# ScalarE rounds the weight matrix to the fp4 grid as sizes and scaled signs, VectorE joins them, and all queues get other orders

**Trace summary.** How to read it: one execution, slowest core, us unless ns; L and a number is a source line. 1 busy time by engine, 2 the same in 40 slices (tenths; PEclk the granted TensorE clock), 3 DMA queues, 4 the chain that set the end, 5 groups by cost and what they waited for, 6 DMA issues and landing times.

```text
span 1025.6 us, 16546 instructions
## 1 busy us (share of the span) xinstructions
PE 923.1 (90%) x4272; PEld 764.0 (74%) x4272; DVE 804.1 (78%) x1319; ACT 560.6 (55%) x1101; POOL 721.5 (70%) x580
## 2 busy tenths in 40 slices
PE   2876899989998999989998999989998999898964
PEld 2664778878886888878887888878887888686643
DVE  7989777787959686887868696878778795988873
ACT  3133554466545564556555664655446655558984
POOL 5234866678686777678677868677667868777984
PEclk9887999989999999999998999989998999999997
DMA  6104565266625554256615553456525662566401
GB/s 191 60 21 135 149 153 132 52 154 156 152 59 144 140 139 123 61 159 164 150 39 155 152 139 87 111 144 157 131 54 153 156 150 58 145 189 162 104 31 51
DMA packets 153577, 124.61 MB, mean 121 GB/s; under 512 B 33616, under 2 KB 132176, under 8 KB 153552
## 3 DMA queue, kind: packets, MB, share of 16 engines
q1 hardware_dynamic: 153552, 124.33, 47.0%
HBM read 45.48 MB, written 3.28 MB: 48 GB/s over the span
## 4 chain that ended last, share of the span: by engine, by line
PE 73%; DVE 12%; POOL 4%; SPq 3%; issue 3%; DMA 2%; ACT 1%; DVEq 0%; POOLq 0%; ACTq 0%
PE ps_s L605 25%; PE ps_r L657 14%; PE ps_s L628 6%; PE ps_s L630 6%; PE ps_s L629 6%; PE ps_o L642 5%; PE ps_o L644 5%; PE ps_o L643 5%; SPq L488 3%; POOL pT L917 1%; DVE kT_lo L1058 1%; DVE qT_lo L1058 1%; DVE rope_b L1046 1%; DVE rope_b L1047 1%; DVE prob L1074 1%
## 5 line engine op out<-in xcount | busy, mean ns | idle before, releaser
L917 POOL TENSOR_TENSOR pT<-pT,pT_hi 128x512 fp32r<-128x512 f32 x288 | 381.5, 1342 | 139.7 <-ACT pT_hi L792 139.5
L782 ACT ACTIVATE prob<-ps_s,neg_max 128x128 f32<-128x128 f32 (+7 forms) x256 | 188.2, 740 | 157.0 <-DVE neg_max L1069 132.0
L792 ACT CAST pT_hi<-pT 128x512 fp32r<-128x512 f32 x288 | 172.3, 618 | 101.7 <-PE ps_o L644 73.2
L1069 DVE CUSTOM_DVE_ANT_0 ps_s<-ps_s,mask_b 128x128 f32<-128x128 f32 (+7 forms) x256 | 190.2, 768 | 47.9 <-PE ps_s L630 46.4
L1074 DVE STREAM_TRANSPOSE prob<-prob 128x768 f32<-128x768 f32 (+4 forms) x192 | 182.2, 965 | 42.5 <-ACT prob L782 41.6
L628 PE MATMUL ps_s<-kT_hi,qT_hi 128*128 128x512 f32 (+3 forms) x384 | 140.7, 366 | 40.0 <-DVE kT_lo L1058 35.1
L630 PE MATMUL ps_s<-kT_hi,qT_lo 128*128 128x512 f32 (+3 forms) x384 | 139.0, 362 | 0.0
L629 PE MATMUL ps_s<-kT_lo,qT_hi 128*128 128x512 f32 (+3 forms) x384 | 138.8, 362 | 0.0
L605 PE MATMUL ps_s<-xT_hi,wqkv_hi 128*128 128x512 f32 x384 | 121.9, 399 | 13.3 <-ACT prob L782 8.8
L922 POOL TENSOR_TENSOR oT_lo<-o_sb,oT_hi 128x512 fp32r<-128x512 f32 x64 | 83.4, 1303 | 61.5 <-ACT oT_hi L798 60.9
L912 POOL TENSOR_TENSOR rope_a<-rope_a,rope_b 128x1024 f32<-128x1024 f32 (+1 forms) x48 | 98.2, 2046 | 34.9 <-DVE rope_b L1047 34.9
(11 more groups left out here) (104 smaller groups left out, 1600.1 us busy)
## 6 DMA issues: line engine op xcount, KB each, us to landing
pT<-prob SPq DMA_DIRECT2D x192, 128.0 KB, 2.7
pT<-prob SPq DMA_DIRECT2D x192, 96.0 KB, 2.4
inv_b<-inverses SPq DMA_DIRECT2D x64, 256.0 KB, 3.4
pT<-prob SPq DMA_DIRECT2D x128, 112.0 KB, 2.5
pT<-prob SPq DMA_DIRECT2D x128, 80.0 KB, 2.2
stage<-in_L_attn_wq_dram SPq DMA_DIRECT2D x32, 256.0 KB, 2.9
stage<-in_L_attn_wo_dram SPq DMA_DIRECT2D x64, 128.0 KB, 2.8
pT<-prob SPq DMA_DIRECT2D x64, 64.0 KB, 2.1
```

The costliest lines, as they stand in the source:

```text
L782: nc.scalar.activation(to[:, i], src, ACT.Exp, bias=neg_max[:, c:c + 1], scale=-1.0, accum_out=row_sum[:, c:c + 1]).then_inc(exp_done, 1)
L792: nc.scalar.copy(by_quad(pT_hi[:, b % HI_BUFS, :]), pT_block(b).bitcast(F32)).then_inc(pT_hi_done, 1)
L917: nc.gpsimd.tensor_tensor(block, block.bitcast(F32), by_quad(pT_hi[:, b % HI_BUFS, :]).bitcast(F32), ALU.subtract).then_inc(pT_lo_done, 1)
L1069: nc.vector.tensor_tensor_reduce(scores, scores, mask_b[:, SEQ - width:SEQ], -1.0, 3.0e38, ALU.add, ALU.min, neg_max[:, c:c + 1]).then_inc ...
```

**Timings so far.**

| what | value |
|---|---|
| median of 3 runs | 1026.41 us (1025.17 to 1026.69) |
| profiled execution: its time / its span | 1027.44 / 1025.6 us |
| PE busy | 923.1 us (90%) |
| DVE (VectorE) busy | 804.1 us (78%) |
| POOL (GpSimd) busy | 721.5 us (70%) |
| ACT (ScalarE) busy | 560.6 us (55%) |
| mean granted TensorE clock | 0.958 of full speed |

**Reference program.**

```python
def nearest_grid(xs):      # +-{0, 0.5, 1, 1.5, 2, 3, 4, 6}
    return GRID[jnp.argmin(jnp.abs(xs[..., None] - GRID), axis=-1)]

def quant_per_group(w):    # 512 x 512, groups of 128
    wg = w.reshape(-1, 128)
    scale = jnp.max(jnp.abs(wg), axis=-1, keepdims=True) / 6.0
    return (nearest_grid(wg / scale) * scale).reshape(w.shape)

def quant_per_token(x):
    x = jnp.clip(x, -3.0, 3.0)
    scale = jnp.max(jnp.abs(x), axis=-1, keepdims=True) / 6.0
    return nearest_grid(x / scale) * scale

# x: (1, 1024, 512); 32 query heads, 8 key/value heads of 128; rotary embedding, causal mask
x = x + layernorm(attention(layernorm(x), wq, wk, wv) @ wo)
x = x + layernorm(quant_per_token(layernorm(x)) @ quant_per_group(weight).T + bias)
```

**Modification.** Before, VectorE did a whole 128x512 row block of weights in thirteen instructions: times the inverse scales, three roundings by adding and taking away a large number (grids of 0.5, 1 and 2), clamps, four sums, times the scales. After, ScalarE makes the absolute value times the inverse scale (four groups), three rounded copies by a lift and a drop each, the sign, and the sign times the scale (four groups): fifteen instructions, as a new task y. VectorE clamps and adds the three sizes and multiplies by the scaled sign in four instructions. The sizes and one lift stay in f32 in two tiles of y_acc that the clamped copies held. All five queues and the DMA list get other orders, in the first part, the body and the last part; shown are the first part, and the body of TensorE, ScalarE and VectorE.

```diff
     ("TensorE", "first"): """
-        N0' N1' N2' N3' N4' N5' N6' P0' P1' N7' P2' P3' U0' S0' S1' S2' S3' S4' P4' S5' O0' S6' S7' P5' U1'
-        O1' O2' S8' S9' S10'""",
+        N0' N1' N2' N3' N4' N5' P0' P1' N6' P2' N7' U0' P3' S0' S1' S2' S3' S4' P4' S5' S6' S7' P5' O0' O1'
+        O2' U1' S8' S9' S10'""",
     ("TensorE", "body"): """
-        O3 O4 O5 W0 S11 S12 S13 W1 O6 O7 O8 S14 S15 S16 O9 W2 O10 O11 O12 S17 W3 S18 O13 O14 S19 P0' S20 O15
-        O16 O17 S21 W4 S22 O18 O19 O20 S23 P1' O21 O22 O23 P2' O24 W5 O25 O26 O27 P3' O28 O29 U0' S0' O30
-        O31 W6 S1' O32 S2' S3' S4' O33 O34 O35 P4' W7 S5' S6' O0' S7' P5' O1' U1' O2' S8' S9' S10'""",
+        W0 O3 O4 O5 S11 W1 O6 O7 S12 O8 O9 S13 S14 S15 S16 W2 S17 O10 O11 W3 O12 O13 O14 S18 S19 P0' O15 S20
+        O16 O17 S21 S22 O18 O19 O20 S23 P1' O21 O22 W4 O23 O24 O25 P2' O26 O27 P3' O28 O29 W5 O30 O31 U0'
+        S0' O32 O33 S1' S2' S3' W6 O34 O35 S4' P4' W7 S5' S6' S7' P5' U1' O0' O1' O2' S8' S9' S10'""",
...
     ("ScalarE", "first"): """
-        N0' N1' N2' N3' K0' K1' N4' K2' K3' N5' N6' C0' N7' C1' U0' C2' V0' S0' S1' S2' L0' C3' E0' S3' L1'
-        L2' S4' S5' E1' S6' E2' L3' S7' U1' C4' E3' O0' C5' V1' E4' E5'""",
+        K0' K1' N0' N1' N2' K2' N3' K3' N4' N5' L0' y0' C0' N6' N7' L1' U0' V0' C1' C2' y1' S0' S1' S2' S3'
+        y2' S4' S5' E0' C3' y3' E1' L2' E2' E3' S6' U1' C4' L3' O0' C5' S7' V1' E4' E5'""",
     ("ScalarE", "body"): """
-        S8 S9 E6 E7 E8 S10 O1 K0' K1' S11 O2 S12 S13 E9 E10 E11 S14 E12 O3 E13 K2' K3' E14 S15 S16 S17 E15
-        S18 E16 E17 O4 S19 E18 E19 E20 S20 S21 C0' E21 E22 S22 E23 S23 E24 O5 E25 C1' E26 E27 E28 C2' U0' O6
-        E29 E30 E31 E32 E33 E34 V0' S0' S1' E35 C3' S2' S3' S4' E0' O7 L0' L1' E1' E2' S5' S6' S7' O0' C4'
-        L2' U1' L3' E3' E4' C5' V1' E5'""",
+        S8 S9 O1 E6 E7 K0' K1' S10 E8 E9 O2 S11 S12 S13 E10 E11 S14 O3 E12 E13 E14 K2' S15 K3' S16 S17 E15
+        S18 E16 E17 E18 S19 E19 E20 O4 S20 S21 E21 E22 E23 S22 S23 E24 E25 C0' E26 O5 E27 C1' E28 C2' U0'
+        E29 E30 E31 E32 E33 E34 V0' O6 S0' E35 S1' S2' S3' C3' E0' O7 S4' L0' L1' S5' S6' S7' E1' E2' U1'
+        L2' L3' C4' C5' E3' O0' V1' E4' E5'""",
...
     ("VectorE", "first"): """
-        A0' A1' I0' B0' B1' A2' A3' N0' B2' B3' A4' A5' A6' B4' A7' N1' B5' Z0' N2' N3' N4' B6' Y0' B7' P0'
-        N5' N6' Y1' P1' N7' C0' P2' C1' C2' V0' P3' S0' S1' S2' D0' R0' D1' S3' S4' Y2' D2' D3' D4' P4' R1'
-        Y3' S5' S6' S7' C3' D5' D6' O0' P5' D7' C4' C5' V1' R2' R3' S8'""",
+        A0' A1' B0' B1' A2' A3' I0' B2' N0' N1' N2' A4' B3' A5' A6' N3' B4' B5' Z0' B6' A7' N4' N5' P0' B7'
+        Y0' P1' N6' C0' N7' P2' C1' C2' V0' P3' S0' S1' S2' D0' Y1' S3' D1' S4' R0' D2' D3' R1' P4' S5' Y2'
+        D4' D5' C3' S6' S7' P5' Y3' R2' O0' D6' C4' C5' D7' V1' S8' R3'""",
     ("VectorE", "body"): """
-        O1 S9 S10 D8 D9 D10 W0 S11 S12 R4 D11 O2 S13 W1 S14 D12 D13 O3 W2 S15 D14 D15 S16 S17 S18 W3 D16 D17
-        O4 D18 R5 S19 P0' S20 D19 S21 D20 D21 C0' O5 W4 S22 S23 D22 D23 R6 P1' R7 P2' W5 O6 C1' C2' P3' S0'
-        V0' D0' S1' D1' S2' S3' D2' S4' O7 W6 R0' D3' D4' R1' C3' P4' S5' S6' D5' R2' S7' O0' D6' D7' P5' W7
-        C4' C5' R3' V1' S8'""",
+        O1 S9 D8 D9 W0 S10 S11 O2 D10 D11 W1 R4 S12 S13 D12 S14 D13 S15 O3 W2 D14 D15 S16 S17 S18 D16 S19 R5
+        D17 O4 D18 P0' D19 S20 S21 S22 R6 D20 S23 D21 O5 D22 W3 R7 P1' W4 D23 C0' P2' C1' O6 P3' W5 C2' V0'
+        S0' D0' S1' S2' S3' R0' D1' D2' D3' O7 S4' W6 C3' R1' D4' P4' S5' S6' D5' S7' R2' D6' D7' P5' O0'
+        C4' C5' V1' W7 R3' S8'""",
...
     ("GpSimd", "first"): """
-        A0' A1' A2' A3' A4' A5' K0' K1' A6' A7' K2' K3' P0' P1' P2' L0' P3' L1' E0' L2' P4' E1' E2' M0' P5'
-        L3' O0' E3'""",
+        A0' A1' K0' A2' K1' A3' A4' K2' A5' K3' A6' A7' P0' P1' L0' P2' P3' P4' E0' L1' E1' L2' P5' E2' L3'
+        O0' E3' M0'""",
...
     ("DMA", "first"): """
-        x0' x1' e0' m0' x2' x3' K0' w0' K1' K2' K3' L0' c0' n0' L1' I0' D0' D1' L2' D2' I1' L3' D3' q0' J0'
-        D4' D5' D6' J1' D7' I2'""",
+        x0' x1' K0' x2' K1' m0' e0' x3' K2' K3' w0' c0' L0' L1' n0' D0' D1' I0' D2' L2' J0' D3' I1' D4' D5'
+        L3' q0' I2' D6' J1' D7'""",
...
@@ -308,10 +308,10 @@
 
 
         w_early = y_acc[:, 0:4, :]
-        grid_room = [y_acc[:, i:i + 2, :].rearrange("p t d -> p (t d)").bitcast(BF16).rearrange("p (a d) -> p a d", d=DIM)
-                     for i in (4, 6)]
-        w_clamped, w_rounded, w_levels = grid_room[0], grid_room[1][:, 0:3], grid_room[1][:, 3, :]
+        w_sizes, w_lift = y_acc[:, 4, :], y_acc[:, 5, :]
+        grid_room = y_acc[:, 6:8, :].rearrange("p t d -> p (t d)").bitcast(BF16).rearrange("p (a d) -> p a d", d=DIM)
         causal_f = rope_b[:, 0:P]
+        w_rounded, w_levels = grid_room[:, 0:3, :], grid_room[:, 3, :]
 
 
         ps_s = pb("ps_s", [P, SLOTS, 2 * BANK])
@@ -809,6 +815,42 @@
                 c = n % 8
                 return nc.scalar.activation(dst, src, ACT.Identity, bias=ln_bias[:, c:c + 1], scale=rstd[:, c:c + 1])
 
+            def round_weight(r):
+
+                row = w_early[:, r, :]
+
+                def group(ap, k):
+                    return ap[:, k * P:(k + 1) * P]
+
+                def lift(i, to):
+                    nc.scalar.activation(to, w_sizes, ACT.Identity, bias=magic[:, i:i + 1]).then_inc(w_lifted, 1)
+
+                def drop(i, src):
+                    act.wait_ge(w_lifted, 3 * r + i + 1)
+                    nc.scalar.activation(w_rounded[:, i, :], src, ACT.Identity, bias=magic[:, 3 + i:4 + i]).then_inc(w_rounded_done, 1)
+
+                if r == 0:
+                    act.wait_ge(magic_set, 2 * len(ROUND))
+                    act.wait_ge(w_scaled, 1)
+                else:
+                    act.wait_ge(w_quant_done, r)
+                for k in range(KT):
+                    nc.scalar.activation(group(w_sizes, k), group(row, k), ACT.Abs,
+                                         scale=w_inv[:, KT * r + k:KT * r + k + 1]).then_inc(w_sized, 1)
+                act.wait_ge(w_sized, KT * (r + 1))
+                lift(0, w_lift)
+                nc.scalar.activation(row, row, ACT.Sign).then_inc(w_signed, 1)
+                drop(0, w_lift)
+                act.wait_ge(w_rounded_done, 3 * r + 1)
+                lift(1, w_lift)
+                act.wait_ge(w_signed, r + 1)
+                for k in range(KT):
+                    nc.scalar.activation(group(row, k), group(row, k), ACT.Copy,
+                                         scale=w_scale[:, KT * r + k:KT * r + k + 1]).then_inc(w_signs_scaled, 1)
+                drop(1, w_lift)
+                lift(2, w_sizes)
+                drop(2, w_sizes)
+
             def round_tokens(t):
 
                 if t == 0:
...
@@ -1107,7 +1151,7 @@
                 chained(nc.vector.scalar_tensor_tensor(w_scale[:, :], w_rest[:, :], 1.0 / GRID_MAX, w_quot[:, :], ALU.mult,
                                                        ALU.add))
                 chained(nc.vector.tensor_scalar(w_inv[:, :], w_scale[:, :], TINY, None, ALU.max))
-                chained(nc.vector.reciprocal(w_inv[:, :], w_inv[:, :]))
+                nc.vector.reciprocal(w_inv[:, :], w_inv[:, :]).then_inc(w_scaled, 1)
 
             def clamp_parts(rounded, clamped, ready):
                 ready(1)
@@ -1118,22 +1162,15 @@
                 return low, nc.vector.tensor_scalar(rounded[:, 2, :], rounded[:, 2, :], GRID_MAX, -GRID_MAX, ALU.min, ALU.max)
 
             def quantised_weight(r):
-                def grouped(one):
-                    return one[:, r * KT:(r + 1) * KT].rearrange("p (k i) -> p k i", i=1).to_broadcast([P, KT, P])
-
-                row = w_early[:, r, :]
-                by_group = row.rearrange("p (k i) -> p k i", k=KT)
-                chained(nc.vector.tensor_tensor(by_group, by_group, grouped(w_inv), ALU.mult))
-                made = [counted(nc.vector.tensor_scalar(w_rounded[:, i, :], row, big, -big, ALU.add, ALU.add))
-                        for i, big in enumerate(ROUND)]
-                low, high = clamp_parts(w_rounded, w_clamped, lambda i: dve.wait_ge(dve_step, made[i]))
-                chained(high)
-                chained(nc.vector.tensor_tensor(w_levels, w_clamped[:, 0, :], w_clamped[:, 1, :], ALU.subtract))
-                chained(nc.vector.tensor_tensor(w_levels, w_levels, w_clamped[:, 2, :], ALU.add))
-                chained(nc.vector.tensor_tensor(w_levels, w_levels, w_clamped[:, 3, :], ALU.subtract))
-                chained(nc.vector.tensor_tensor(w_levels, w_levels, w_rounded[:, 2, :], ALU.add))
-                nc.vector.tensor_tensor(by_group, w_levels.rearrange("p (k i) -> p k i", k=KT), grouped(w_scale),
-                                        ALU.mult).then_inc(w_quant_done, 1)
+                halves, ones, twos = (w_rounded[:, i, :] for i in range(3))
+                dve.wait_ge(w_rounded_done, 3 * r + 2)
+                chained(nc.vector.tensor_scalar(ones, ones, 2.0, 4.0, ALU.max, ALU.min))
```

(64 more changed lines are left out.)

**Effect.** About level: a run takes 0.35% less time than it did.

The changed kernel takes 1022.15 us (median of 18 runs, 1019.45 to 1026.15) beside 1025.51 us of the kernel before in the same comparison: ratio 0.9965, 95% interval 0.9955 to 0.9976, so about 3.6 us faster (0.35% of 1025.5).

A forecast was written before the change was run, and what follows sets the result against it. The prediction took VectorE to bound the first stage: 1026.4 us, minus 9.5 for rows 2 and 3, plus 2 for ScalarE, zero for the loop, gives 1019 us, 8 times in 10 between 1006 and 1031.

The forecast's parts named there:

- VectorE paces the stage before the loop: First stage, before the loop over head groups: VectorE sets the pace, busy 20.89 and 23.00 us in two 25 us stretches.
- A row costs VectorE 2.5 us after the change, 10 us in all; 18 us go: Weight rounding, first stage: one 0.42 us pass and three of 0.7 us stay per row; VectorE loses about 18 of 28.5 us.
- At most 9.5 us come off the path with rows 2 and 3: Chain of waits, first stage: rows 2 and 3 take 14.5 us together; 5 us of short passes stay.
- 2 us back for rows on ScalarE between the exponentials: First stage: ScalarE gains 34 us of work; rows 1 to 3 between exponentials delay freeing score banks, costing 2 us.
- The loop counts zero: Loop, about 875 us: new orders could move each of seven turns a few tenths of a us either way; counted zero.
- The strongest way to the other side: the new body makes TensorE wait 1.5 us more in each turn: Loop body, output projection first: seven longer turns eat the gain, giving about 1030 us; chance of slower 0.21.

**Why the prediction was right in direction and twice too large.**

The weights are rounded in four blocks of 128 rows, here called rows 0 to 3. The main cause of the gain: this rounding left VectorE, which paces the stage before the loop. With the new rounding and the new first part alone, the rest as before, the kernel took 1023.33 us, 0.9969 of before (0.9954 to 0.9984); the whole change measured 0.9965. With all new orders but the twelve old instructions a row (the prediction counts thirteen) it took 1034.84 us, 1.0073: the orders alone bring nothing, and without the new rounding they cost 7.5 us. The new rounding with the old orders was not run, so the gain is shown for the rounding together with the orders of the first part. Half of the forecast is missing: the two rows on the path gave up 4.6 us of VectorE's time where the sum had 9.5, since the row that mattered most ran beside GpSimd at 1.64 us an instruction and not 0.69. That this passes to the kernel's time one to one was not tested.

**"VectorE paces the stage before the loop."** It held. It is busy 20.89 and 23.00 us of the two stretches of 25 us before, and with the old rounding in the new orders TensorE waited 18.6 us at one place for VectorE.

**"A row costs VectorE 2.5 us after the change, 10 us in all; 18 us go."** This is the term that was mis-sized. In the trace the first two rows take it, 38.49 to 40.95 us and 64.38 to 66.81 us. Row 2 took 4.7 us and row 3 took 6.1 us; the four lines of the new rounding sum to 15.3 us where the old ones summed to 28.5, so 13 go, not 18. The reason stands in the timeline of the changed kernel, row 3 on VectorE first and then GpSimd (start, length):

```profile
91.46 1.64 DVE L1168 SCALAR_TENSOR_TENSOR y_acc<-y_acc 128x512 bf16<-128x512 bf16 x1
93.13 1.63 DVE L1170 SCALAR_TENSOR_TENSOR y_acc<-y_acc 128x512 bf16<-128x512 bf16 x1
94.79 1.63 DVE L1172 SCALAR_TENSOR_TENSOR y_acc<-y_acc 128x512 f32<-128x512 bf16 x1
```

```profile
91.23 1.31 POOL L956 TENSOR_TENSOR rope_a<-rope_a,rope_b 128x512 f32<-128x512 f32 x1
92.50 1.70 POOL L961 TENSOR_TENSOR pT<-pT,pT_hi 128x512 fp32r<-128x512 f32 x1
94.17 1.70 POOL L949 TENSOR_TENSOR wo_lo<-stage,wo_hi 128x512 fp32r<-128x512 f32 x1
```

One of the three joining instructions takes 0.69 us while GpSimd rests and 1.63 to 1.74 us while GpSimd works. In the traces of the five kernels with the new rounding, 36 of the 57 ran with GpSimd at work for at most 23% of their length, all at 0.69 us; 21 ran with it at work for 66% or more, all at 1.63 us or longer. It is not ScalarE or TensorE: in row 2 of the changed kernel both are at work beside the first two, which take 0.69 us, and the third, begun at 79.33 us just behind a GpSimd instruction at 79.24 us, takes 1.74 us. No run kept GpSimd at rest during row 3. The trace before shows the same of the old multiplication by the inverse scales: 0.68 us for row 0, and 1.75 to 2.86 us for the other three rows, each begun while GpSimd was at work. The Trainium skill, in "SBUF — State Buffer", section "Who interferes with whom", says that a VectorE instruction with two inputs in SBUF contends with a GpSimd instruction that reads SBUF, by an exclusive hold of a shared pair of ports; the trace agrees, 1.64 us beside 0.69. The clamp ahead of them, which has one input, was stretched as well: 0.25 to 0.29 us at rest, and 0.62 to 1.49 us in the seven places where GpSimd was at work for 90% of its length or more.

**"At most 9.5 us come off the path with rows 2 and 3."** It held as a bound, but the sum took the bound itself as its term. Rows 2 and 3 together took VectorE 15.4 us before and 10.8 us after, so 4.6 us came off. Row 3 took VectorE 7.5 us before (81.8 to 89.3 us) and 6.1 us after, so it gave 1.4 us, not the 5 that 2.5 us a row would leave. It stands ahead of the first output's scaling and of the keys' low part. Leaving row 3 out of the changed kernel brought 1018.99 us, 0.9940 of before, 2.6 us below the changed kernel by the ratios (the two intervals, 0.9922 to 0.9958 and 0.9955 to 0.9976, just touch), and TensorE's next work came 4.4 us earlier: so the row is on the path, with its ScalarE part, which was left out too. Moving only the output's scaling ahead of it brought nothing (1023.77 us, 0.9969); the wait went on to GpSimd, 6.7 us, and to the keys' low part behind the row.

**"2 us back for rows on ScalarE between the exponentials."** The mechanism is seen in the trace, at a larger size; no run took a row off ScalarE alone. ScalarE's part measured 29.8 us against 34 forecast, its five lines being 8.6, 8.5, 5.1, 5.1 and 2.5 us. But row 2 stands between the exponentials from 69.45 to 75.7 us in the chain, and TensorE waited 5.0 us for the exponential behind it, where it waited 0.4 us for one before such scores in the same stretch before. Of the waits of TensorE between 62 and 112 us, 18.3 us before, 17.3 are left: in this stretch of time, most of what VectorE gave up came back as other waits.

The Trainium skill, in "ScalarE: Activation LUTs", section "Table sets: the hidden batching unit", says that copy, identity and abs are in every table set; no run here changed a set between them and the exponentials, the traces before and after each show a single table load, of 1283 ns.

**"The loop counts zero."** About right: a turn grew by 0.35 us, within the few tenths that were allowed, though all to the same side. (The loop was put at about 875 us; its seven turns take 791 us in the trace before, 101.4 to 892.7 us. The sum does not use it.) With the old body in the changed kernel it took 1021.67 us (0.9961), and the difference to the changed kernel (0.9965) is within the intervals. In the traces six turns take 2 us more with the new body, and the changed kernel's lead of 2.0 us at the end of turn 1 is gone at the end of turn 7; the last part is the shorter one with its new orders, 130.1 to 132.4 us in five traces beside 132.9 to 136.1 in three. Put into the kernel before by itself, the new body cost 0.56% (1033.07 us). Why it costs that much beside the old last part, whose end then took 136.1 us instead of 132.9, was not settled.

**"The strongest way to the other side: the new body makes TensorE wait 1.5 us more in each turn."** It didn't happen: TensorE's waits in six turns grew from 25.8 to 26.7 us, and a turn by 0.35 us (678.9 - 676.8 over six).

**What to carry to other kernels.**

Work taken from an engine is worth what the next limit leaves: sum the waits of the bounding engine over the stretch before and after, and see whether they shrank or changed their names. Price a VectorE instruction on SBUF at two durations, with GpSimd at rest and at work, by where it will stand: here 0.69 and 1.64 us; the first two rows paid the price of rest, and the row that mattered paid the other. A bound on what can come off is not yet the amount to expect. New orders belong to the durations that they were made with: taken without the new rounding they cost 0.7%.

**What was not expected of the hardware.**

Which of the two engines began first decided whether VectorE was stretched. In the eight traces the rounding has 220 VectorE instructions, of one input and of two: 158 ran with GpSimd at rest, and 15 began ahead of the GpSimd instruction beside them, all 173 at the duration of rest; 47 began while GpSimd was at work, and 46 of them took longer (the other met the last 0.12 us of GpSimd's). The two-input sums of bf16 took 424 to 427 ns in all sixteen places of the kernel before, one of them with GpSimd at work for 77% of it; that one had begun at 73.87 us, ahead of GpSimd's instruction at 73.97 us. From that kernel alone these sums look less sensitive than the instructions put in. They are not: with all new orders and the old rounding, one that began ahead of GpSimd's kept its 0.42 us, and the next, begun while GpSimd was at work, took 1.40 us (start, length):

```profile
86.56 0.42 DVE L1132 TENSOR_TENSOR y_acc<-y_acc 128x512 bf16<-128x512 bf16 x1
87.02 1.40 DVE L1133 TENSOR_TENSOR y_acc<-y_acc 128x512 bf16<-128x512 bf16 x1
```

```profile
86.78 1.36 POOL L917 TENSOR_TENSOR pT<-pT,pT_hi 128x512 fp32r<-128x512 f32 x1 [2.00 <-ACT pT_hi L792]
```

The three-operand instruction on bf16 takes 691 ns at the least, as long as the one that writes f32.

The six turns of the loop ran at a higher granted clock without becoming shorter. Before and after (start:end, length, busy PE, PEld, DVE, ACT, POOL, clock, DMA):

```profile
215.90:892.70 676.80, 650.99 (x3000) 546.77 (x3000) 528.05 (x829) 372.77 (x757) 497.72 (x348) 0.97 0.50 126
```

```profile
213.90:892.80 678.90, 652.05 (x3000) 535.13 (x3000) 525.87 (x828) 374.53 (x757) 500.88 (x348) 0.99 0.50 126
```

Before, TensorE waits once in a turn for 4.3 us, for the keys' low part, and the clock falls from 2.4 to 1.2 GHz for a few microseconds around it; after, that wait is split into several of 1.4 us at most, and the clock falls in only two of the six turns. TensorE's waits over the six turns are 25.8 us before and 26.7 us after, so in these traces the clock that was kept bought no time.
